# Two small DMA issues moved from SyncE's queue to ScalarE's, and one broadcast load split in two, in a latent-attention loop

**Profiler page.** How to read it: one execution, slowest core, us unless ns; L and a number is a source line. 1 busy time by engine, 2 the same in 40 slices (tenths; PEclk the granted TensorE clock), 3 DMA queues, 4 the chain that set the end, 5 groups by cost and what they waited for, 6 DMA issues and landing times. The chain is left out here.

```text
span 3015.3 us, 62636 instructions
## 1 busy us (share of the span) xinstructions
PE 2634.3 (87%) x15822; PEld 1818.2 (60%) x15822; DVE 1936.2 (64%) x4723; ACT 1428.1 (47%) x2253; POOL 1191.2 (40%) x1686
## 2 busy tenths in 40 slices
PE   3649999999999959999854699999999998999974
PEld 2425554554554449999853355555555556999974
DVE  2678888888888813222167588888888873333327
ACT  0316666666666622222253266666666664444431
POOL 1031212211211225551011588888888873555100
PEclk9969999999999979999955699999999999999986
DMA  6844444444444356664295587878778774777339
GB/s 226 269 92 70 68 75 71 67 75 71 70 72 71 63 215 211 214 207 124 72 284 159 127 192 189 191 187 191 189 189 190 188 181 139 228 229 226 114 104 276
DMA packets 517948, 465.59 MB, mean 154 GB/s; under 512 B 119312, under 2 KB 377200, under 8 KB 515568
## 3 DMA queue, kind: packets, MB, share of 16 engines
q1 hardware_dynamic: 456656, 371.24, 51.3%
q0 software_dynamic: 20000, 55.68, 5.2%
q10 hardware_dynamic: 41216, 37.77, 4.8%
HBM read 221.14 MB, written 115.41 MB: 112 GB/s over the span
## 5 line engine op out<-in xcount | busy, mean ns | idle before, releaser
L1539 DVE TENSOR_REDUCE d_maxima<-d_ps_m 128x1 f32<-128x512 f32 x1024 | 676.0, 687 | 104.4 <-PE d_ps_m L1612 94.8
L1504 ACT ACTIVATE d_probs<-d_ps_s 128x1024 f32<-128x1024 f32 x512 | 503.7, 1022 | 369.5 <-PE d_ps_s L1593 369.5
L2165 ACT ACTIVATE d_probs<-d_ps_s 128x512 f32<-128x512 f32 (+1 forms) x704 | 376.1, 559 | 239.5 <-PE d_ps_s L2364 236.4
L1612 PE MATMUL d_ps_m<-d_k,d_q 96*128 96x512 f32 x1024 | 397.8, 433 | 19.6 <-DVE d_ps_o L1520 19.1
L1018 PEld LDWEIGHTS c_ps_y<-c_down,c_hT 128*128 128x128 f32 x3328 | 406.1, 193 | 11.0
L1018 PE MATMUL c_ps_y<-c_down,c_hT 128*128 128x128 f32 x3328 | 406.7, 276 | 0.0
L1007 PE MATMUL c_ps_h<-c_xT,c_up 128*128 128x256 f32 x1664 | 399.7, 384 | 0.0
L1472 POOL DMA_INDIRECT slots_in<-d_rows,d_index x128 | 124.0, 969 | 691.1 <-DMA d_rows<-xn 632.1
L1042 POOL DMA_INDIRECT routed<-c_y,c_tags x288 | 277.2, 963 | 289.3 <-DVE c_y L1117 215.3
L1612 PEld LDWEIGHTS d_ps_m<-d_k,d_q 96*128 96x128 f32 x1024 | 196.0, 192 | 275.7 <-DVE d_maxima L1539 220.9
L2255 DVE CUSTOM_DVE_ANT_0 d_masked<-d_ps_m,mask 128x384 f32<-128x384 f32 (+1 forms) x512 | 298.0, 620 | 91.8 <-PE d_ps_m L2389 90.2
(11 more groups left out here) (294 smaller groups left out, 3460.3 us busy)
## 6 DMA issues: line engine op xcount, KB each, us to landing
d_qk<-d_parts SPq DMA_DIRECT2D x768, 128.0 KB
c_down<-in_down SPq DMA_DIRECT2D x152, 256.0 KB, 2.9
d_x<-d_x_parts ACTq DMA_DIRECT2D x192, 128.0 KB, 3.5
c_up<-in_up SPq DMA_DIRECT2D x76, 258.0 KB, 2.8
c_up<-in_up SPq DMA_DIRECT2D x76, 256.0 KB, 2.7
c_rows<-slots_in SPq DMA_DIRECT2D x144, 132.0 KB, 2.5
d_q<-q SPq DMA_DIRECT2D x128, 128.0 KB
slots_in<-w_pads POOLq DMA_DIRECT2D x9, 1056.0 KB, 5.7
```

Source lines behind the costliest of these rows:

```text
L1504: act.activation(probs[:, offset % PROBS, 2 * pair:2 * pair + 2, 0:wide], pair_scores(kb, pair), ACT.Exp, scale=L.scale).then_inc(exps, 1)
L1539: dve.tensor_reduce(maxima[:, h, qb:qb + 1], ps_m[r][:, :], AX.X, ALU.max).then_inc(drained, 1)
L1612: mm = pe.matmul(bank[:, 0:wide], q[g][0:M_ROW, h, qb * P:(qb + 1) * P], k[g][0:M_ROW, h, 0:wide], start=True, stop=True)
L2165: act.activation(probs[kb][:, i * heads:(i + 1) * heads, :], ps_s[r][:, 0:heads * wide].rearrange("p (h n) -> p h n", h=heads), ACT.Exp, s ...
```

**Old kernel.**

| what | value |
|---|---|
| median of 3 runs | 3019.96 us (3017.23 to 3021.53) |
| the profiled execution | 3017.23 us, span 3015.3 us |
| busy share of the span | PE 87%, PEld 60%, DVE 64%, ACT 47%, POOL 40% |
| DMA over the span | 465.59 MB, mean 154 GB/s |
| DMA queue q1 (SyncE's issues in the main) | 371.24 MB, 51.3% of 16 engines' span |
| DMA queue q10 | 37.77 MB, 4.8% |

**Computes.**

```python
q_lat = q @ q2l_w.T + q2l_b                      # 16 heads, latent width 32
k_lat = k @ kv2l_w.T + kv2l_b
v_lat = v @ kv2l_w.T + kv2l_b
q_lat = q_lat * cos + _rotate_half(q_lat) * sin
k_lat = k_lat * cos + _rotate_half(k_lat) * sin
q_for_k = q_lat @ wqk_w.T + wqk_b
att = jnp.einsum('bhql,bhkl->bhqk', q_for_k, k_lat) * L ** (-0.5)
att = jax.nn.softmax(jnp.where(causal[None, None], att, -jnp.inf), axis=-1)
y_lat = jnp.einsum('bhqk,bhkl->bhql', att, v_lat)
```

**Modification.** Three edits in `attend_latent`. The load of a tile of rows, one DMA whose source is broadcast to two copies, becomes two DMAs of one copy each, and GpSimd's wait counts both. The two DMAs that write the row maxima leave SyncE's program for ScalarE's, in the same step (`kb == 1`), behind the copy of the output `o`. The three loads of x rows on ScalarE's queue go one step earlier, from `kb == 2` (behind that step's exponentials) to `kb == 1`, right behind the maxima.

```diff
@@ sync @@
-                        sp.dma_start(tile_rows[:, g % 2, :, 0:P],
-                                     xn_view[bass.ds(u, 1)].rearrange("o p n -> (o p) n").unsqueeze(1).to_broadcast(
-                                         [P, 2, P])).then_inc(row_in[g % 2], 16)
+                        for c in range(2):
+                            sp.dma_start(tile_rows[:, g % 2, c, 0:P],
+                                         xn_view[bass.ds(u, 1)].rearrange("o p n -> (o p) n")
+                                         ).then_inc(row_in[g % 2], 16)
...
-                    if kb == 1 and inside(u + 1, UNITS):
-                        mg = unit_at(b, offset, 1)[1]
-
-                        sp.wait_ge(drained, item(b, offset - 1, "turn")[0] + 1)
-                        for part in range(2):
-                            dst = q[mg][M_ROW + part:M_ROW + part + 1, :, :].bitcast(F32)
-                            sp.dma_start(dst.rearrange("part h (t n) -> part (h t) n", n=P), mT[:, mg % 2, part, :]
-                                         ).then_inc(m_in[mg], 16)
@@ gpsimd @@
-                            (targeted, 2 * t + choice + 1), (row_in[i], 16 * (turn + 1)))
+                            (targeted, 2 * t + choice + 1), (row_in[i], 32 * (turn + 1)))
@@ scalar @@
                         act.activation(o[:, :], ps_o[:, :], ACT.Copy).then_inc(o_copied, 1)
+                    if kb == 1 and inside(u + 1, UNITS):
+                        mg = unit_at(b, offset, 1)[1]
+
+                        act.wait_ge(drained, item(b, offset - 1, "turn")[0] + 1)
+                        for part in range(2):
+                            dst = q[mg][M_ROW + part:M_ROW + part + 1, :, :].bitcast(F32)
+                            act.dma_start(dst.rearrange("part h (t n) -> part (h t) n", n=P), mT[:, mg % 2, part, :]
+                                         ).then_inc(m_in[mg], 16)
                     xb, xg, xu = unit_at(b, offset, 6)
-                    if kb == 2 and inside(xu, UNITS):
+                    if kb == 1 and inside(xu, UNITS):
                         if inside(xu - GROUPS, UNITS):
                             carried(act, (x_lo, 1), (x_lo, 2 * (xb + 1)),
-                                    (filled, item(b, offset - 1 - 3 * TPB, "kb")[0] + 1))
+                                    (filled, item(b, offset - 3 * TPB, "kb")[0] + 1))
                         else:
                             carried(act, (x_lo, 1), (x_lo, 2 * (xb + 1)))
                         for i, chosen in enumerate(X_SLOTS):
```

**Effect.** New time over old: 1.0137, so slower.

| | median, us | range, us |
|---|---|---|
| before | 3019.72 | 3017.23 to 3021.53 |
| after | 3061.06 | 3060.34 to 3061.52 |

The ratio is 1.0137, 95% interval 1.0119 to 1.0154: slower by 41.3 us.

The account below looks back on a forecast made before the run. The prediction took TensorE to bound the attention loop and SyncE's relief as nothing; a delay of about 0.1 us x 64 units, near 6 us, gave 3026 us, within 3011 to 3048 us.

Parts of the forecast that it names:

- The loop is held by TensorE, so little can be won: Second layer's attention loop: TensorE busy 195.34 of 200 us, so any re-ordering could win at most about 19 us.
- The relief of SyncE counts nothing: SyncE loses two issues of about 0.6 us per unit, gains one; off the path, so counted as nothing.
- Five issues take 3.07 us and end 2.9 us after the start of the output copy: ScalarE's queue, ahead of kb 2's two exponentials: 0.59 + 1.28 + 1.20 us, starting near 2006.0, ending near 2009.1.
- The projection is 0.1 to 0.3 us late: The q projection needs the first exponential's score bank; that exponential ends near 2009.7, holding TensorE 0.1 to 0.3 us per unit.
- TensorE's other idle time takes up part of it, so count 0.1 us per unit, near 6 us: TensorE's remaining idle time absorbs part of the delay: about 0.1 us x 64, near 6 us, up to 20 us.
- The x loads go out up to 0.3 us later, just ahead of their use: The three x loads on ScalarE's queue would go out up to 0.3 us later, just ahead of their use.

Follow-up runs that it names:

- three (x loads): The changed kernel with the two maxima DMAs put back on SyncE's queue, x loads still ahead of the exponentials, row load split: 3027.13 us, ratio 1.0013.
- four: The changed kernel with one of the two maxima DMAs put back on SyncE's queue: 3031.19 us, ratio 1.0017.

**Why the forecast had the right mechanism and a seventh of its size.**

The forecast was 3026 us, within 3011 to 3048 us; measured were 3061 us. The main cause is the one that it described: five DMA issues now stand in ScalarE's program ahead of the two exponentials of the third step, and the first of these frees the score bank into which TensorE writes the q projection. TensorE waits there 29.3 us over the loop, a wait of which the kernel before has none, and after the start of the output copy, which stands before that step, the projection starts at 4.08 instead of 3.44 us and the matmul behind it at 4.64 instead of 3.90 us. These 0.74 us in 57 units make 42 of the 43.8 us by which the loop grew. In the one unit where only two issues stand ahead, the last that has a projection, the projection started 3.51 us after the output copy, without a wait. With the same five DMAs on the same queue, but put behind that one exponential, the kernel took 3027.04 us, 1.0004 of the kernel before.

- **The loop is held by TensorE, so little can be won.** Right. TensorE was busy 195.34 of 200 us, and no order of these DMAs that was run came out measurably faster.
- **The relief of SyncE counts nothing.** Right. The split row load alone gave 1.0004 of before, and moving the maxima off SyncE's queue beside it, with the x loads left where they were, gave no gain (1.0011). The Trainium skill, "DMA: Bandwidth & Descriptors", section "Issuing engines are not separate DMA queues", states that issuing from several engines saves only the sequencer's time for the issue, which it calls usually small relative to the DMA. The traces agree: the moved issues gained no time, and a load of 128 KB took 0.62 us to issue and 3.5 us to land (medians of the kernel before). But what decided here was not that relation. It was the instruction that stood behind five issues of about 0.6 us each, two of them for DMAs of only 8 KB.
- **Five issues take 3.07 us and end 2.9 us after the start of the output copy.** Too small. They ended 3.25 us after it: the x issues took 0.65 us each instead of 0.62, and a gap of 0.2 us lay between the maxima and the x loads. The exponential then started 0.18 us later still, at 3.43 us.
- **The projection is 0.1 to 0.3 us late.** This is the term that was mis-sized most: it measured 0.64 us, and 0.74 us at the matmul behind. The projection started 0.65 us after the exponential had started, and the slack had an end at 3.44 us. An exponential that starts by 2.8 us costs nothing, one that starts at 3.43 us costs 0.64 us. The forecast stood near the edge, where an error of 0.5 us in the exponential's start (2.93 us forecast, 3.43 us measured) turns 0.14 us into 0.64 us. Taken over 57 units, that is about 28 of the 35 us by which the forecast fell short.
- **TensorE's other idle time takes up part of it, so count 0.1 us per unit, near 6 us.** This step failed too: none of it was taken up. TensorE was 98% busy, and its stall was paid in full and a little more, 0.74 us in each of 57 units. The discount had no row behind it. It was the smaller miss, though: 0.3 us in each of 64 units, the top of the forecast's own term with nothing taken off, would have been 19 us. The count of 64 was too high, as only 58 units have a projection and 57 were late.
- **The x loads go out up to 0.3 us later, just ahead of their use.** Too small, and without effect. The first went out 1.29 us after the output copy instead of 0.63 us, 0.66 us later, and the loop of the changed kernel has no wait of TensorE's matmuls for them. With only these put back behind both exponentials there was such a wait, 4.7 us in the loop, and the kernel took 1.0011 of before.

How the slack was spent shows in six kernels. One unit of each stands for its loop; each is told by the number of issues ahead of the first exponential, the start of that exponential and of the projection after the output copy, and the time against before:

| issues ahead | exponential, us | projection, us | ratio |
|---|---|---|---|
| none (before) | 0.48 | 3.44 | 1 |
| two (maxima) | 1.28 | 3.44 | 1.0011 |
| three (x loads) | 2.01 | 3.44 | 1.0013 |
| four | 2.74 | 3.44 | 1.0017 |
| five (the change) | 3.43 | 4.08 | 1.0137 |
| seven, same bytes | 5.04 | 5.69 | 1.0744 |

The projection doesn't move until the exponential's start plus 0.65 us passes 3.44 us, and then it moves with it. With four issues ahead some units were already past the edge (12 of 46 between 1800 and 2400 us, with the projection at 3.50 to 3.62 us). The rest of 0.1% in the rows of two and three isn't explained: it is about the width of the intervals. The last row has more than the issues give, 181 us above the change, where 1.61 us in 57 units make 92 us; there the granted clock of TensorE fell below 1.00, and what part of the rest is its own was not isolated.

**What to carry to other kernels.**

A DMA issue costs its engine's sequencer time whatever its size (0.60 to 0.65 us here, from 4 to 128 KB), and what pays is the instruction behind it: before moving one onto a compute engine's queue, list the next instructions there, find who waits for each, and add up issue times against that one's slack, with the gaps for waits. If the sum comes near the slack, treat the outcome as a threshold and price the overrun at full size on a busy engine, times the number of trips. The order within the queue is then the cheap remedy: the same five issues, put behind the one exponential that TensorE waits for, cost nothing that could be measured (1.0004 of before).

**What the runs showed of the hardware.**

A DMA of 8 KB held ScalarE's sequencer 0.60 us and one of 4 KB 0.635 us, about as long as one of 128 KB (0.62 to 0.65 us; all are medians over a kernel's loop). So cutting two DMAs of 8 KB into four, with the same bytes, put TensorE's projection 1.6 us later in each unit.

With stalls of TensorE of about 0.5 us per unit of 13.2 us the granted clock stayed at 1.00; with 2.1 us per unit of 16.0 us it was 0.85 to 0.95 over 100 us windows of this loop, and the kernel lost more than its issues account for. That the stalls lowered the clock is not shown by a run of its own.
